# Scaling the output weights by the norm weights on ScalarE or on VectorE, in a fused Mamba-2 and mixture-of-experts layer

## The edit

The same four blocks are scaled after the same four steps' own work, by `activation` with `Copy` and a scale per partition on ScalarE, instead of `tensor_scalar` on VectorE. The semaphore `s_normed` still counts four signals.

```diff
@@ in the pass of ScalarE
                            ACT.Copy).then_inc(a_done.sem, 1)
                 if q + 1 < Q and g == 5:
                     decay(q + 1, 0)
+                if s in range(OUT_NORM_AT, OUT_NORM_AT + NX // 2, 2):
+                    act.wait_ge(s_raw_out, 16)
+                    o = (s - OUT_NORM_AT) // 2 * 4
+                    for n in range(o, o + 4):
+                        ins = fn(wo[:, n, :], wo[:, n, :], ACT.Copy, scale=norm_w[:, n:n + 1])
+                    ins.then_inc(s_normed, 1)
                 if s == Z_SPLIT_AT[0]:
                     act.wait_ge(s_ffn.sem, s_ffn.at(KC - 1))
                     scale_known(WZ)
@@ in the pass of VectorE
                 for i, at in enumerate(Z_SPLIT_AT):
                     if s == (at + 1) // 2 * 2 + 1:
                         split_low(WZ, i, s_lo_z)
-                if 0 <= s - OUT_NORM_AT < NX // 2:
-                    dve.wait_ge(s_raw_out, 16)
-                    o = (s - OUT_NORM_AT) // 2 * 4
-                    for n in range(o, o + 4):
-                        ins = v.tensor_scalar(wo[:, n, :], wo[:, n, :], norm_w[:, n:n + 1], None, ALU.mult)
-                    ins.then_inc(s_normed, 1)
                 if s in TOTAL_AT:
                     add_result(TOTAL_AT[s])
```

## The computation

```python
xn = _layernorm(x)
# the state-space branch
zxbcdt = (xn @ W_in + b_in) * mup_vector          # z, x, B, C, dt
xBC = silu(causal_conv4(xBC) + conv_b)
a = exp(dt * -exp(A_log))
states = associative_scan(combine, (a, dt * x * B))
y = einsum('blhps,blhs->blhp', states, C) + D_param * x
y = y * silu(z)
y = (yg * rsqrt(mean(yg * yg) + EPS)).reshape(Bb, Ll, D_SSM) * norm_w   # 8 groups of 256
attn = y @ W_out + b_out                          # W_out: 2048 x 256
# the expert branch: a shared expert and 8 routed ones, top 2
ffn = shared_out + sparse_out
return x + attn + ffn
```

## Baseline

| | before |
|---|---|
| time, median of 3 runs (lowest to highest) | 331.41 us (330.23 to 348.65) |
| profiled execution: time, span of the slowest core | 331.38 us, 329.6 us |
| spans of the 8 cores | 324.5 to 329.6 us |
| TensorE matmul busy | 288.9 us (88%) |
| VectorE busy | 254.0 us (77%) |
| ScalarE busy | 208.3 us (63%) |
| GpSimd busy | 113.6 us (34%) |
| granted TensorE clock, mean of the slowest core | 0.958 |
| chain that ended last | TensorE 37%, VectorE 6%, ScalarE 3% |

### Profiler output for the unedited kernel

One profiled execution on the slowest core, in us unless ns is written; L12 is line 12 of the kernel. 1 busy time (PEld: TensorE's weight loads), 2 busy tenths in 40 slices (PEclk: granted clock), 3 DMA queues, 4 the chain that ended last, 5 costly groups with the idle time before them and its releaser, 6 DMA issues. The chain is left out here.

```text
span 329.6 us, 6343 instructions; the slowest of 8 cores (324.5 to 329.6 us)
## 1 busy us (share of the span) xinstructions
PE 288.9 (88%) x2423; PEld 184.3 (56%) x2423; DVE 254.0 (77%) x468; ACT 208.3 (63%) x388; POOL 113.6 (34%) x120
## 2 busy tenths in 40 slices
PE   0636968976999999999998799999969999899995
PEld 0613953552455554544443355898856786457884
DVE  3079688989996959999999953878998684975443
ACT  1269364858898876998595535657963778963000
POOL 2020030211713324137343125357893660532300
PEclk9969877999799999999999989999997999999999
DMA  7998600000000000010000058106510110000001
GB/s 192 309 333 273 250 0 2 0 1 2 0 2 1 3 0 2 3 64 0 2 0 1 0 96 288 34 4 131 191 33 11 26 34 0 2 0 1 2 0 64
DMA packets 8157, 19.41 MB, mean 59 GB/s; under 512 B 1024, under 2 KB 5728, under 8 KB 7232
## 3 DMA queue, kind: packets, MB, share of 16 engines
q1 hardware_dynamic: 8128, 19.01, 19.3%
HBM read 17.96 MB, written 1.05 MB: 58 GB/s over the span
## 5 line engine op out<-in xcount | busy, mean ns | idle before, releaser
L1578 DVE SCALAR_TENSOR_TENSOR arena<-arena,parm 128x512 f32<-128x512 f32 x45 | 35.5, 836 | 5.3 <-ACT arena L1063 4.4
L611 PE MATMUL bank<-xh,gu_h 128*128 128x512 f16 (+1 forms) x68 | 27.1, 398 | 8.2 <-DVE gu_l L1478 3.1
L1578 DVE SCALAR_TENSOR_TENSOR late<-arena,parm,late 128x512 f32<-128x512 f32 x42 | 29.2, 747 | 0.6 <-ACT late L1063 0.5
L1062 ACT ACTIVATE arena<-bank,ev_bias,ev_scale 128x512 f32<-128x512 f32 x29 | 22.7, 781 | 9.3 <-PE bank L613 5.4
L1004 PE MATMUL bank<-gu_l,xbc 128*128 128x256 f32 x128 | 28.2, 380 | 0.0
L612 PE MATMUL bank<-xl,gu_h 128*128 128x512 f16 (+1 forms) x68 | 27.0, 396 | 0.0
L613 PE MATMUL bank<-xh,gu_l 128*128 128x512 f16 (+1 forms) x68 | 26.8, 394 | 0.0
L1004 PEld LDWEIGHTS bank<-gu_l,xbc 128*128 128x128 f32 x128 | 24.2, 190 | 4.1 <-DVE wd_l L1809 0.8
L1778 DVE SCALAR_TENSOR_TENSOR xbc<-xbc,parm,bank 128x128 f32<-128x128 f32 x64 | 19.2, 343 | 8.7 <-PE bank L865 8.7
L1809 DVE SCALAR_TENSOR_TENSOR wd_l<-bank,gv,wd_l 128x256 f32<-128x256 f32 x32 | 14.0, 480 | 13.7 <-PE bank L1004 12.9
L661 PE MATMUL bank<-xbc 128*128 128x128 bf16 (+1 forms) x110 | 11.7, 274 | 13.5 <-DMA xbc<-w_x 10.8
(11 more groups left out here) (260 smaller groups left out, 801.2 us busy)
## 6 DMA issues: line engine op xcount, KB each, us to landing
xbc<-w_x SPq DMA_DIRECT2D x4, 640.0 KB, 10.2
xbc<-w_down SPq DMA_DIRECT2D x1, 2176.0 KB, 8.9
arena<-c_rows SPq DMA_DIRECT2D x32, 64.0 KB, 2.8
gu_h<-w_z SPq DMA_DIRECT2D x1, 2048.0 KB, 9.7
gu_l<-w_out SPq DMA_DIRECT2D x1, 2048.0 KB, 12.1
xbc<-w_gu SPq DMA_DIRECT2D x1, 1152.0 KB, 23.9
arena<-x SPq DMA_DIRECT2D x2, 512.0 KB, 8.7
xbc<-w_gu SPq DMA_DIRECT2D x1, 1024.0 KB, 15.5
```

The costliest lines, as they stand in the source:

```text
L611: mm(o, wh, rh, start=start, stop=False)
L1062: fn(u[n % RU][:, TAPS - 1:UW], b[:, :], ACT.Identity, bias=ev_bias[:, j:j + 1], scale=ev_scale[:, j:j + 1])
L1578: ins = v.scalar_tensor_tensor(a, uu[:, j:j + TT], w, a, ALU.mult, ALU.add)
```

## On the chip

About level: a run takes 0.4% more time than it did.

With the scalings on ScalarE the kernel took 332.73 us (median of 20 runs, lowest 331.19) against 331.39 us for the kernel before (20 runs, lowest 329.26). The ratio is 1.004, 95% interval 1.0026 to 1.0055: slower by 0.9 to 1.8 us. The ratio leaves disturbed executions out; each side had one (348.65 us before, 363.42 us after).

The account below looks back on a forecast made before the run. TensorE was taken to set the time, busy 8.00 of 8.00 us from 255 to 263 us. The four places sum to 0 + 1.2 + 0 + 0.1 = 1.3 us on 331.4; predicted 332.6 us, range 330.0 to 334.8.

Parts of the forecast that it names:

- Taking the scalings off VectorE: In the pass over 32 head groups: VectorE idles 8.7 us before its sums, so removing 7.7 us of scalings gives almost nothing.
- The price of a scaling: One ScalarE activation of 128x256 estimated at 0.37 us, four at 1.5 us, from 0.54 us (128x512) and 0.29 us (128x128).
- The four scalings of step 17: First four on ScalarE: fall into its wait of 3.24 us before 248.88, cost 0.
- The four of step 19: Second four, behind evictions: group 22's exponentials slip from 255.90 to about 257.5; TensorE stops about 1.2 us at the gate product.
- The four of step 21: Third four, ahead of exponentials at 262.79: 0.55 us idle in front, about 0.95 us left, banks filled over 1 us after.
- The four of step 23: Fourth four: delay exponentials and a decay by 1.3 us; at most 0.2 us reaches the end, 0.1 in the sum.
- Nothing behind gives the loss back: After the four places: TensorE stays full to the end, so the lost time is not recovered.
- The rival: VectorE and GpSimd stop disturbing each other, sums and masks come earlier, ScalarE's work fits its gaps: 330.0 us; no separate chance.

## Afterwards

### Why the prediction was right

The time (332.6 us forecast, 332.73 us measured) and its direction were right, and so was the mechanism. Several sizes were a little off, and some of the closeness of the time is luck: the sum of 1.3 us on 331.4 us makes 332.7 us and not the 332.6 us that was given, the marks on TensorE show 1.48 us, and the measured difference is known only to 0.9 to 1.8 us.

The main cause of the slower time is one stop of TensorE. At step 19 ScalarE had two transpositions to take and then the exponentials of group 22. The change put four scalings between them, the exponentials came late, and their PSUM bank, the one that the gate product of step 21 fills next, was free 1.13 us after TensorE was ready, on all 8 cores. From the transpositions of step 19 to the gate product of step 21 TensorE took 3.16 us before and 4.44 us after, and moving these four scalings alone, back to VectorE or only ahead of the two evictions on the same engine, brought 3.16 us again. With them alone on ScalarE the kernel took 332.07 us against 330.36 for the kernel before in the same runs, a ratio of 1.004 like that of the whole change.

- **Taking the scalings off VectorE is worth almost nothing.** This was forecast because VectorE stood idle for 8.7 us before its sums anyway, waiting for TensorE. It held: with the scaling left out on both engines the kernel took 331.01 us against 330.36, ratio 1.0016 (0.9989 to 1.0042), and TensorE took 71.94 us from the transpositions of step 19 to the last matmul, as before.
- **The price of a scaling.** The estimate was 0.37 us for one and 1.5 us for four, from operations of 512 and 128 columns. Measured were 1.70 us for four, 0.42 us each, so the estimate was 0.2 us too low. It was a line between two operations that differ: the exponential of 128 columns takes a bias from a tile, the operation of 512 columns takes no operand besides its input, and the scalings take a scale from a tile. That this is the missing part is argued, not tested. In *ScalarE: Activation LUTs*, section "What ACT_TABLE_LOAD costs", the Trainium skill gives 186 ns + 0.833 ns per column, 93 ns more for each operand that is a pointer to a column, and an overlap of 93 ns between two in a row. For 256 columns and one pointer that makes an estimate of 492 ns for one and 1.69 us for four; this trace has a median of 500 ns (492 to 508) and 1.69 to 1.70 us, so it agrees.
- **The four scalings of step 17: forecast 0, as they fall into a wait of ScalarE.** It held. ScalarE waited for the first gate product anyway, 3.24 us before on the slowest core and still 2.02 us after.
- **The four of step 19: forecast a stop of TensorE of 1.2 us, from exponentials that slip by about 1.6 us.** Measured 1.28 us. The exponentials started at 256.55 us, behind the scalings that started at 254.95 us, and not when their bank was full: a slip of 1.60 us. That this is the forecast size although four scalings take 1.70 us and not 1.5 us is luck: each row of ScalarE starts about 0.1 us before the row ahead of it ends, and the forecast left that out on both sides of the scalings. The order agrees with the Trainium skill, *PSUM — Partial Sum Buffer*, section "Engine vs sequencer instructions", which says that ScalarE's queue is strictly first in, first out.
- **The four of step 21: forecast 0, as ScalarE has 0.55 us idle there and its banks are wanted later.** It held; between the gate product of step 21 and the matmuls of step 25 TensorE took 10.23 us before (267.63 - 257.40) and 10.25 us after (267.98 - 257.73).
- **The four of step 23: forecast at most 0.2 us, in the sum 0.1, from exponentials and a decay that come 1.3 us late.** Measured 0.20 us, the upper bound. Counted from the gate product of step 21, the exponentials came 1.62 us late and the decay 1.18 us. The bound was a judgement and named no bank; the stop came at the exponents of group 29, whose bank held those of group 27. The 0.20 us stay when step 19's four are back on VectorE and are gone when step 19's four alone are on ScalarE. That they belong to step 23, and not to 17 or 21, is read from the trace; no kernel had step 23 alone.
- **Nothing behind gives the loss back.** It held: from the gate product of step 21 to the last matmul TensorE took 68.79 us before and 68.99 us after.

Together TensorE lost 1.28 + 0.20 = 1.48 us, against a forecast sum of 1.3 us and a difference of the medians of 1.34 us.

**The rival** was that VectorE and GpSimd no longer disturb each other and the time falls to 330.0 us. The disturbance is seen, the gain is not. The kernel before had this timeline of the two engines (L1837 are the scalings, L1388 and L1395 products of GpSimd):

```profile
254.52 1.14 DVE L1837 TENSOR_SCALAR gu_l<-gu_l,parm 128x256 f32<-128x256 f32 x4
...
261.77 2.16 DVE L1837 TENSOR_SCALAR gu_l<-gu_l,parm 128x256 f32<-128x256 f32 x4
262.38 1.40 POOL L1388 TENSOR_TENSOR arena<-arena 128x512 f32<-128x512 f32 x1 [1.41 <-ACT arena L1192]
...
267.43 2.53 DVE L1837 TENSOR_SCALAR gu_l<-gu_l,parm 128x256 f32<-128x256 f32 x4
268.19 1.09 POOL L1395 TENSOR_TENSOR arena<-arena,dt 128x512 f32<-128x512 f32 x1
```

Four scalings that took 1.14 us while GpSimd stood idle took 2.16 and 2.53 us beside it, and GpSimd's product (L1388) took 1.40 us there against 1.26 us after. That agrees with the Trainium skill, *SBUF — State Buffer*, section "SBUF: two separate sides", by which the two engines share one pair of ports under an exclusive lock. But no wait of another engine is put down to these scalings or these products, and with the scalings left out TensorE took the same 71.94 us.

### What to carry to other kernels

An engine with a third of its time idle is not free to take work at any place: what counts is what stands right behind the new work in its queue, and how many fills of the shared banks later the engine that sets the end needs the bank again (here the third). Put such work in front of an operation that waits for the busy engine anyway (here 2.51 us of gap for 1.70 us of work), not behind it: with the four scalings moved one position ahead, the stop of 1.28 us was gone. And before moving work off an engine, look whether it was waiting for the bottleneck already: 7.7 us of it here were worth nothing.

### What else the runs showed

A wait of TensorE ahead of all this is mostly followed by a lower granted clock. At step 18 TensorE waits 2.0 to 2.4 us for a weight split of VectorE, in all six kernels. Before, on core 7:

```profile
244.00:254.00 10.00, 9.19 (x126) 6.12 (x127) 8.44 (x22) 3.71 (x10) 4.06 (x3) 0.83 0.07 12
```

After, on core 7, the stretch from 245 to 255 us:

```profile
245.00:255.00 10.00, 7.64 (x128) 5.45 (x127) 8.21 (x16) 5.47 (x16) 5.54 (x4) 1.00 0.06 15
```

The mean of 0.83 mixes the levels of 2.4 and 1.2 GHz: TensorE was busy for 0.19 us from 243 to 245 us, and from 246 to 249 us it was full and stood at 0.50, which is 1.2 GHz. After, it was busy for 0.07 us from 245 to 247 us and stayed at 1.00, which is 2.4 GHz. From the gate product of step 18 to the transpositions of step 19, the same work took 7.51 us in the first case and 5.86 us in the second, 1.65 us apart, more than the whole effect of the change. In one execution of each kernel, about 7.5 us were taken by all 8 cores before, 5 after, 6 with step 19's scalings back on VectorE, 6 with step 19's alone on ScalarE, 8 with them ahead of the evictions and 8 with no scaling: 41 of 48, one of them with 7.34 us. The clock fell so unevenly over kernels and cores that I compared the kernels from a point behind it. The spans of the slowest cores, 329.6 and 330.1 us, differ by less than the medians for this reason: core 7, the slowest after, was one of those at the full clock and reached the transpositions of step 19 at 253.29 us, 0.95 us earlier than core 1 before (254.24 us), and then lost 1.49 us. What makes the clock fall on one core and not on another stays open, and so does whether the change has a part in it; over the executions that the ratios are taken from, the mean granted clock was 0.965 both for the kernel after and for the kernel before beside the experiments.
